# Routed experts on sorted rows instead of all rows through every expert

### Which function is being tuned?

```python
def _L0_ffn_ref(x, router_w, sg, su, sd, wg, wu, wd):
    flat = x.reshape(-1, D)
    shared = jax.nn.silu(flat @ sg) * (flat @ su) @ sd
    probs = jax.nn.softmax(flat @ router_w, axis=-1)
    topk_p, topk_i = jax.lax.top_k(probs, K_TOP)          # K_TOP = 2
    topk_p = topk_p / (jnp.sum(topk_p, axis=-1, keepdims=True) + 1e-09)
    cw = jnp.zeros((N, E)).at[jnp.arange(N)[:, None], topk_i].add(topk_p)
    h = jax.nn.silu(jnp.einsum('nd,edf->nef', flat, wg)) * jnp.einsum('nd,edf->nef', flat, wu)
    eo = jnp.einsum('nef,efd->ned', h, wd)
    return shared + jnp.einsum('ned,ne->nd', eo, cw)
...
x = x + _L0_ffn_ref(_layernorm(x), ...)
```

### Which lines change?

The rows are sorted by expert on the chip. VectorE marks each row's two experts; two matmuls count, for each row, how many rows ahead of it chose the same expert. From that comes a place for each pair of row and expert: the first 128 rows of expert e go to block e, later ones to one of 7 extra blocks, whose owners are also computed. GpSimd scatters the normalised rows to a zeroed scratch in DRAM with eight indirect transfers. The shared expert stays as it was. Then 15 blocks of 128 rows follow: rows are loaded and turned, gate and up are three-matmul products with the rows as the stationary operand, the hidden rows are turned, and down is a plain fp32 matmul with unsplit weights. For the extra blocks the SP engine reads the expert's number and loads that expert's weights. Each block's result is stored to a second scratch; at the end eight indirect gathers fetch each row's two results, and VectorE adds them with the shares. The host lays the weights out so that each partition's 8 KB of a matrix is contiguous. The loops over blocks are unrolled.

The diff, cut to its core:

```diff
-                sp.dma_start(keep["raw"][w][:], d[WEIGHTS[w]][0].rearrange("(t p) n -> p t n", p=P)).then_inc(keep["raw_landed"][w], 16)
+                sp.dma_start(keep["split_raw"][w], d[WEIGHTS[w]][0]).then_inc(keep["split_landed"][w], 16)
+            sp.wait_ge(wo_done, BATCH)
+            sp.dma_start(keep["split_raw"][3], d["gate"][1]).then_inc(keep["split_landed"][3], 16)
+            sp.dma_start(keep["down_room"], d["down"][1]).then_inc(keep["down_landed"][0], 16)
+            sp.wait_ge(const_ready, 3 + GROUP + 1)
+            sp.dma_start(d["row_scratch"].rearrange("(j p) n -> p j n", p=P),
+                         zeros[:].unsqueeze(1).to_broadcast([P, BLOCKS, DIM])).then_inc(keep["rows_zeroed"], 16)
...
-            def expert(e, first, last):
-                if not first:
-                    for w in (GATE, UP, DOWN):
-                        wait(sp, raw_lo[w], e)
-                        sp.dma_start(raw[w][:], d[WEIGHTS[w]][e].rearrange("(t p) n -> p t n", p=P)).then_inc(raw_landed[w], 16)
-            run(sp, expert)
+            def load_unit(v, expert):
+                sp.wait_ge(split_lo, v - 3)
+                sp.dma_start(raw[v % 4], d[WEIGHTS[(v - 3) % 2]][expert]).then_inc(raw_landed[v % 4], 16)
+            def load_down(j, expert):
+                if j >= 3:
+                    sp.wait_ge(e_down_done, j - 2)
...
+            def load_rows(j):
+                if j >= 3:
+                    sp.wait_ge(rows_turned, j - 2)
+                sp.dma_start(rows[:, j % 3, :], d["row_scratch"][j * P:(j + 1) * P, :]).then_inc(rows_landed[j % 3], 16)
...
+            load_unit(unit_of(0, UP), 1)
+            load_unit(unit_of(1, GATE), 2)
+            load_down(1, 2)
+            load_unit(unit_of(1, UP), 2)
+            load_unit(unit_of(2, GATE), 3)
+            sp.wait_ge(scattered, 16 * 2 * BATCH)
+            load_rows(0)
+            load_rows(1)
+            sp.wait_ge(owner_ready, 1)
+            for j in range(2, BLOCKS):
+                if j > 2:
+                    find_expert(j)
+                    load_unit(unit_of(j, GATE), expert_of[j])
+                load_unit(unit_of(j, UP), expert_of[j])
+                load_rows(j)
+                load_down(j, expert_of[j])
             for b in range(BATCH):
-                sp.wait_ge(y_added, BATCH * (ALL_EXPERTS - 1) + b + 1)
+                sp.wait_ge(out_ready, b + 1)
                 sp.dma_start(d["out"][b], y[:, b, :]).then_inc(y_stored, 16)
             sp.wait_ge(y_stored, 16 * BATCH)
+        @block.gpsimd
+        def _(pool):
+            pool.wait_ge(keep["rows_zeroed"], 16)
+            pool.wait_ge(pos_ready, 1)
+            for b in range(BATCH):
+                for k in range(2):
+                    nc.gpsimd.indirect_dma_start(d["row_scratch"], bass.IndirectOffsetOnAxis(pos[:, k, b:b + 1], 0),
+                                                 x_norm[:, b, :], None).then_inc(scattered, 16)
+            for i in range(2):
+                pool.wait_ge(e_stored[i], 16 * ((BLOCKS + 1 - i) // 2))
+            for b in range(BATCH):
+                for k in range(2):
+                    nc.gpsimd.indirect_dma_start(gathered[k][:, b, :], None, d["y_scratch"],
+                                                 bass.IndirectOffsetOnAxis(pos[:, k, b:b + 1], 0)).then_inc(fetched[b], 16)
...
-            split_high(UP, 0)
+            def split_high(v):
+                act.wait_ge(raw_landed[v % 4], 16 * (v // 4 + 1))
+                if v == 4:
+                    act.wait_ge(gate_up_done, KT)
+                elif v == 5:
+                    act.wait_ge(gate_up_done, KT)
+                elif v == 6:
+                    act.wait_ge(shared_done, BATCH)
+                elif v >= 7:
+                    act.wait_ge(up_done if (v - 7) % 2 else gate_done, (v - 7) // 2 + 1)
+                nc.scalar.activation(w_hi[v % 4], raw[v % 4], ACT.Copy).then_inc(split_hi, 1)
+            def rows_high(j):
+                act.wait_ge(rows_turned, j + 1)
+                if j >= 2:
+                    act.wait_ge(up_done, j - 1)
+                nc.scalar.activation(rt_hi[:, j % 2], ps_rows, ACT.Copy).then_inc(rt_hi_ready, 1)
...
+            for j in range(BLOCKS + 1):
+                if j + 1 < BLOCKS:
+                    split_high(unit_of(j + 1, GATE))
+                if j >= 1:
+                    act.wait_ge(h_turned, j)
+                    if j >= 3:
+                        act.wait_ge(e_down_done, j - 2)
+                    nc.scalar.activation(ht[:, (j - 1) % 2], ps_turn, ACT.Copy).then_inc(ht_ready, 1)
+                if j < BLOCKS:
+                    act.wait_ge(gate_done, j + 1)
+                    if j >= 2:
+                        act.wait_ge(e_hidden_ready, j - 1)
+                    nc.scalar.activation(silu[:, j % 2, :], ps_gate[:, 0, :], ACT.Silu).then_inc(e_silu_ready, 1)
+                if j + 1 < BLOCKS:
+                    rows_high(j + 1)
+                    split_high(unit_of(j + 1, UP))
+                if j >= 1:
+                    act.wait_ge(e_down_done, j)
+                    if j >= 3:
+                        act.wait_ge(e_stored[(j - 1) % 2], 16 * ((j - 1) // 2))
+                    nc.scalar.activation(y_out[:, (j - 1) % 2, :], ps_y[:, (j - 1) % 2, :], ACT.Copy).then_inc(y_copied, 1)
+                    act.wait_ge(y_copied, j)
+                    nc.scalar.dma_start(d["y_scratch"][(j - 1) * P:j * P, :], y_out[:, (j - 1) % 2, :]).then_inc(e_stored[(j - 1) % 2], 16)
         @block.vector
...
+            def find_places():
+                dve.wait_ge(ranks_done, 1)
+                def seen(i):
+                    return extra[:, i, 4:4 + EXPERTS]
+                link(nc.vector.tensor_scalar(count[:, 0, :], counts, P + 0.5, None, ALU.is_gt))
...
+                link(nc.vector.tensor_reduce(pos_f[:], spread[:], AX_X, ALU.add))
+                nc.vector.tensor_copy(pos[:], pos_f[:]).then_inc(pos_ready, 1)
...
+            split_low(1)
+            choose()
+            split_low(2)
...
+                    find_places()
+                    find_owners()
+                if f == 1:
+                    shares()
+                    split_low(3)
+            split_low(4)
+            for b in range(BATCH):
...
+            split_low(4)
+            for b in range(BATCH):
+                dve.wait_ge(shared_done, b + 1)
+                nc.vector.tensor_tensor(y[:, b, :], ps_y[:, b, :], x3[:, b, :], ALU.add).then_inc(y_added, 1)
+            rows_low(0)
+            for j in range(BLOCKS):
+                if j + 1 < BLOCKS:
+                    split_low(unit_of(j + 1, GATE))
+                dve.wait_ge(e_silu_ready, j + 1)
+                dve.wait_ge(up_done, j + 1)
+                if j >= 2:
+                    dve.wait_ge(h_turned, j - 1)
+                nc.vector.tensor_tensor(hidden[:, j % 2, :], ps_up[:, 0, :], silu[:, j % 2, :], ALU.mult).then_inc(e_hidden_ready, 1)
+                if j + 1 < BLOCKS:
+                    rows_low(j + 1)
+                    split_low(unit_of(j + 1, UP))
+            for b in range(BATCH):
+                dve.wait_ge(fetched[b], 32)
+                dve.wait_ge(y_added, b + 1)
+                nc.vector.scalar_tensor_tensor(y[:, b, :], gathered[0][:, b, :], top[:, b, 0:1], y[:, b, :],
+                                               ALU.mult, ALU.add).then_inc(first_added, 1)
+                dve.wait_ge(first_added, b + 1)
+                nc.vector.scalar_tensor_tensor(y[:, b, :], gathered[1][:, b, :], top[:, b, 1:2], y[:, b, :],
+                                               ALU.mult, ALU.add).then_inc(out_ready, 1)
...
+            def turn(to, source, t):
+                return nc.tensor.transpose(to[:, t, :], source[:, t * P:(t + 1) * P], keep["ident"][:])
+            def rank_tokens():
+                pe.wait_ge(before_ready, 1)
+                nc.tensor.matmul(ps_y[:, 0, 0:(BATCH + 1) * EXPERTS], ones[:], before[:].rearrange("p b e -> p (b e)"),
+                                 start=True, stop=False)
+                nc.tensor.matmul(ps_y[:, 0, 0:BATCH * EXPERTS], below[:], both[:].rearrange("p b e -> p (b e)"),
+                                 start=False, stop=True).then_inc(ranks_done, 1)
...
+                if f == 0:
+                    rank_tokens()
+            pe.wait_ge(split_lo, DOWN + 1)
+            pe.wait_ge(pos_ready, 1)
+            for t in range(KT):
...
+            pe.wait_ge(rows_landed[0], 16)
+            for t in range(KT):
+                tr = turn(ps_rows, rows[:, 0, :], t)
+            tr.then_inc(rows_turned, 1)
...
+                    if j < BLOCKS:
+                        mm = product(ps_gate[:, 0, :], (rt_hi[:, j % 2, t, :], rt_lo[:, j % 2, t, :]),
+                                     (w_hi[v % 4][:, t, :], w_lo[v % 4][:, t, :]), t == 0, t == KT - 1)
+                    if j >= 1:
+                        tr = turn(ps_turn, hidden[:, (j - 1) % 2, :], t)
...
```

(271 more changed lines are left out.)

56 lines of the change are left out of this document (34 added, 22 removed).

### What does the profiler show before the change?

One profiled execution on the slowest core, in us unless ns is written; L12 is line 12 of the kernel. 1 busy time (PEld: TensorE's weight loads), 2 busy tenths in 40 slices (PEclk: granted clock), 3 DMA queues, 4 the chain that ended last, 5 costly groups with the idle time before them and its releaser, 6 DMA issues. The chain is left out here.

```text
span 1563.8 us, 26331 instructions
## 1 busy us (share of the span) xinstructions
PE 1500.2 (96%) x9280; PEld 1252.8 (80%) x9280; DVE 874.7 (56%) x1464; ACT 786.3 (50%) x1222; POOL 823.4 (53%) x684
## 2 busy tenths in 40 slices
PE   5899999999999999999999999999679999999999
PEld 2588888887888888888888888888556688888887
DVE  7355655665656566556566656555445655444453
ACT  2356666665666666566666566655421232333331
POOL 4457767776767777667777677676614300000000
PEclk9999999999999999999999999999879989999999
DMA  6576766665776766566766667666652023322220
GB/s 227 177 128 115 117 127 125 111 139 103 127 129 111 135 110 129 109 128 121 122 122 115 133 126 117 114 100 103 148 200 70 0 82 116 109 98 80 80 81 27
DMA packets 115039, 180.37 MB, mean 115 GB/s; under 512 B 12240, under 2 KB 48080, under 8 KB 114896
## 3 DMA queue, kind: packets, MB, share of 16 engines
q1 hardware_dynamic: 114896, 178.59, 55.0%
HBM read 104.62 MB, written 6.82 MB: 71 GB/s over the span
## 5 line engine op out<-in xcount | busy, mean ns | idle before, releaser
L570 POOL TENSOR_TENSOR p_parts<-probs,p_parts 128x512 fp32r<-128x512 f32 x256 | 339.7, 1346 | 250.0 <-ACT p_parts L608 249.8
L608 ACT ACTIVATE p_parts<-probs 128x512 fp32r<-128x512 f32 x256 | 147.8, 625 | 245.1 <-PE ps_o L836 235.5
L704 DVE TENSOR_TENSOR probs<-ps_s,probs 128x1024 f32<-128x1024 f32 x128 | 156.7, 1224 | 156.8 <-ACT probs L614 156.8
L788 PE MATMUL ps_v<-wv_hi,x_hi 128*128 128x512 f32 x512 | 207.7, 406 | 3.4 <-PEq L167 3.4
L649 ACT ACTIVATE probs<-probs 128x1024 f32<-128x1024 f32 x128 | 135.9, 1061 | 145.5 <-POOL probs L577 145.1
L789 PE MATMUL ps_v<-wv_lo,x_hi 128*128 128x512 f32 x512 | 202.5, 395 | 0.0
L803 PE MATMUL ps_k<-x_hi,wk_hi 128*128 128x512 f32 x512 | 201.9, 394 | 0.0
L790 PE MATMUL ps_v<-wv_hi,x_lo 128*128 128x512 f32 x512 | 201.4, 393 | 0.0
L805 PE MATMUL ps_k<-x_hi,wk_lo 128*128 128x512 f32 x512 | 199.6, 390 | 0.0
L804 PE MATMUL ps_k<-x_lo,wk_hi 128*128 128x512 f32 x512 | 199.3, 389 | 0.0
L832 PE MATMUL ps_o<-p_parts,v_hi 128*65 128x128 f32 x1024 | 194.1, 225 | 1.6 <-POOL p_parts L570 1.6
(11 more groups left out here) (185 smaller groups left out, 2998.2 us busy)
## 6 DMA issues: line engine op xcount, KB each, us to landing
queries<-q_scratch SPq DMA_DIRECT2D x256, 128.0 KB, 6.0
keys<-wo_room SPq DMA_DIRECT2D x128, 256.0 KB, 5.6
keys<-turned_odd SPq DMA_DIRECT2D x128, 256.0 KB, 5.6
row_room<-in_ctx SPq DMA_DIRECT2D x64, 256.0 KB, 6.2
gate_raw<-in_gate SPq DMA_DIRECT2D x9, 1024.0 KB, 5.4
up_raw<-in_up SPq DMA_DIRECT2D x9, 1024.0 KB, 7.3
down_raw<-in_down SPq DMA_DIRECT2D x9, 1024.0 KB, 5.3
q_scratch<-q_stage SPq DMA_DIRECT2D x8, 512.0 KB, 3.9
```

Source lines behind the costliest of these rows:

```text
L570: nc.gpsimd.tensor_tensor(p_parts[:, 1, j, :], probs[:, pair % 2, j, :], p_parts[:, 0, j, :].bitcast(F32), ALU.subtract).then_inc(p_lo_rea ...
L704: nc.vector.tensor_tensor(mine, ps_s[:, :, :, 0, :].rearrange("p j i n -> p (j i) n"), mine, ALU.add).then_inc(s_taken, 1)
L788: nc.tensor.matmul(out, x_hi[:, buf, k, cols], wv_hi[:, k, heads], start=(k == 0), stop=False)
```

### How long did it take before?

| what | value |
|---|---|
| time, median of 3 runs (lowest to highest) | 1569.48 us (1567.14 to 1569.74) |
| profiled execution: own time / span | 1565.62 us / 1563.8 us |
| PE busy in the span | 1500.2 us, 96% |
| PEld, DVE, ACT, POOL busy | 80%, 56%, 50%, 53% |
| DMA: moved, share of 16 engines (q1) | 180.37 MB, 55.0% |
| HBM read / written | 104.62 MB / 6.82 MB |
| a 1 MB weight load, issue to landing (gate, up, down) | 5.4, 7.3, 5.3 us |
| a 256 KB load of context rows, issue to landing | 6.2 us |

### What was expected?

The prediction took TensorE to bound the expert stage, transfers nearly level: 55 + 165 + 30 = 250 us against 305, 55 us less. It forecast 1516 us, range 1488 to 1560.

### Did it help?

The edit saved 5.8% of the run time.

The kernel now takes 1478.62 us (1474.36 to 1479.58) against 1569.41 us, both medians of four runs: a ratio of 0.9419, 95% interval 0.9399 to 0.9440.

The account below looks back on a forecast made before the run.

Parts of the forecast that it names:

- TensorE sets the pace, with the transfers nearly level: Expert blocks: TensorE bounds them at 11 us each, while each block's 3.67 MB needs 334 GB/s of transfers.
- all three terms: Expert stage: 55 us up to block 0, 165 us for 15 blocks, 30 us behind them, 250 us in all.
- the start of block 0: Expert stage: ranks, eight scatters and first rows partly hide behind the shared expert; block 0 starts 55 us in.
- The 2 us apiece: Scatters ahead of the blocks and gathers behind them: each indirect transfer assumed to take 2 us, shown by no row.
- the block's price: Each of 15 blocks: 24 split matmuls, four full fp32 matmuls and eight transposes take 11 us, 165 in all.
- The 1.9 us: Within each block: eight transposes with their loads take 1.9 us, from 16 that took 2.4 us.
- the other two parts: Within each block: 24 split matmuls take 5.6 us and four full fp32 matmuls 3.5 us.
- the 30 us behind the blocks: End of the stage: last block's drain and store, eight indirect gathers, additions and output store take 30 us.
- The other side: Blocks: weights arrive at about 200 GB/s, a block lasts 18 us, kernel about 1620 us; chance of slower 0.12.

Follow-up runs that it names:

- the kernel with two products: The changed kernel, with gate and up of the 15 blocks leaving out the product of low row part with high weights: 1467.84 us, 0.9373 of the kernel before.

### Why the time fell by more than predicted

**Main cause.** The gain is TensorE's work that is no longer done: TensorE was busy for 302 of the expert stage's 305 us before, and for 186 of 213 us after. Eight dense experts of 144 split matmuls at 0.233 us were 268 us. In their place stand 15 blocks of 128 rows with 9.84 us of work each, 148 us: 360 split matmuls (83 us), 60 full fp32 matmuls (52 us) and 120 transposes (13 us). With seven of the 15 blocks left out the kernel took 1408.71 us, 70 us less again, 10.0 for each block. What the routing adds in series is 21 us behind the last down product; ahead of the blocks it adds next to nothing, as block 0 starts 38 us into the stage, 2 us behind the shared expert's last matmul.

**Right: TensorE sets the pace, with the transfers nearly level.** The prediction had TensorE bound the blocks, at 11 us each, and 334 GB/s of transfers beside it. In the middle 100 us of the blocks TensorE was 98% busy, and the transfers moved 360 GB/s at 0.95 busy. With the down matrices loaded for the first three blocks alone and all of TensorE's work kept, the kernel took 1471.84 us, only some 5 us less, and a block 9.83 us. With 8 of a block's 24 split matmuls left out instead, 28 us of work, it took 1467.84 us: 7 to 11 us came back, as TensorE's waits for rows grew from 2.5 to 12.7 us and its clock fell behind two of them. With both left out it took 1448.98 us, 25 to 30 us less. The Trainium skill, "DMA: Bandwidth & Descriptors", section "Specifications", sets the fabric's ceiling at 435 GB/s and HBM's limit per core at about 358 GB/s; the fullest stretch of 100 us here, with the 8 split matmuls left out, averaged 380 GB/s at 0.97 busy, below the first and above the second, and where such a limit and the measurement differ the measurement decides.

**Wrong: the sizes of all three terms.** The prediction put 55 us up to block 0, 165 us for the blocks and 30 us behind them, 250 us in all. The stage took 37.9, 154.3 and 21.0 us, 213.2 in all. The three misses, 17.1, 10.7 and 9.0 us, have the same sign and add up to the 36.8 us between 250 and 213.2.

**The first miss: the start of block 0, 55 us into the stage.** It was 37.9. Ranks and places took 3.0 us of small VectorE operations and ran beside TensorE's gate and up of the shared expert; GpSimd issued a scatter in 1.24 us on average, and the eight were done 15 us after the first began. The rows of block 0 were asked for 5 us before the shared expert's last matmul, so the whole piece was hidden, with some 2 us to spare: with each scatter issued twice the kernel took 1492.12 us, 13.5 us more, 10.4 of it an idle TensorE waiting for the rows and 2.6 the lower clock behind that pause. The 2 us apiece that was assumed was near; what failed was letting 17 us stick out behind the shared expert instead of setting the end of the scatters against the shared expert's. The Trainium skill, "Perfetto Trace Analysis", section "DMA Instruction — SWDGE (GPSIMD)", says that such a record ends when the descriptors are written and not when the data has moved; the trace agrees, with 1.24 us of record against 4.4 us from issue to landing.

**The second: the block's price, 11 us, of which 1.9 us were eight transposes.** A block's work is 9.84 us, and eight transposes cost 0.9: four stand in 0.45 us. The 1.9 us were half of the 2.4 us for 16 transposes before, 1.2, and 0.7 more for their weight loads, but such a load, 0.14 us, starts while the matmul ahead of it still runs. With 0.16 us in the other two parts this made 15 blocks 17.4 us too dear. Against that the sum had no waits: 6.7 us, three waits for rows among them, lie in the 154.3 us, so the term came out 10.7 us too large and not 17.4.

**The third: the 30 us behind the blocks.** Behind the last down product it was 21.0 us, 14.1 of them from the first gather's issue to the last one's landing, near the 16 that 2 us apiece give for eight. The 30 us fit only the 29.8 us from the start of the last `hidden` to the end. That stretch holds the last two down products, 7 us, which the 15 whole blocks had counted already, so this fit would come of counting them twice.

**The other side.** The prediction's way to a slower kernel, weights at about 200 GB/s because stores, scatters and waits break the stream, did not happen. With the weights laid out as before, in 2 KB pieces, the kernel took 1475.73 us, the same, at 359 GB/s. So the layout is no part of the gain, and the pace of 298 to 302 GB/s read from short bursts of the kernel before was no limit. The Trainium skill, "DMA: Bandwidth & Descriptors", section "Specifications", asks for at least 512 B per transfer for the full rate; 2 KB and 8 KB pieces giving the same time agree with it.

**Other parts of the change.** A down product in plain fp32 takes 3.44 us for four matmuls, where twelve split ones at 0.233 would take 2.8, so it costs TensorE time and saves none. Unrolling the loop can have given at most the 3.3 us that TensorE was idle in the stage before. A split matmul keeps its 0.23 us with the rows as the stationary operand. A dense kernel with the fp32 down product alone was not tried, so that part rests on the work counted. Nor was it tried whether rows asked for ahead of the weights, or on another queue, would end the waits for rows.

### What carries over to other kernels?

Before a new serial piece is added to the sum, put its end beside the end of the work that runs meanwhile: only what sticks out counts. Price short matmuls and transposes by the distance between their starts, and add nothing for weight loads that run beneath them. Draw the border between two terms of a sum at one event, so that no piece is counted on both sides. When work on one engine is halved, see what rate the other resource then needs: here a further 28 us of TensorE work was worth 7 to 11 us, as the transfers had come nearly level.

### What did the runs show of the hardware?

- An indirect scatter of 128 rows of 2 KB took GpSimd 0.96 to 2.7 us (1.24 on average), a gather 0.94 to 1.3 us (1.02 on average); 0.30 us lay between two, and the data had landed 4.2 to 4.4 us after issue (medians).
- Over 100 us, loads and stores together reached 360 GB/s at 0.95 busy in the change and 380 at 0.97 with TensorE's work cut. Pieces of 2 KB moved 359 GB/s as well, with the DMA engines at 1.01.
- A small load behind a full stream is slow: 256 KB of rows took 10.1 us to land, against 3.0 us where the stream had gaps.
- A full fp32 matmul took 0.86 us (3.44 for four) where a split one took 0.23, and a transpose 0.11 us where its record has 0.27.
- After TensorE had stood idle for 10.4 us its granted clock was 0.67 from 1310 to 1320 us, with split matmuls 0.43 us apart; after a wait of 2.9 us in the kernel with two products it was 0.66 from 1360 to 1365 us.
